# Residual sum, output split and value-weight splits moved in the opening; expert weights split in attention's last step; weighing by key tile

## The chip, the cores and the metric

The kernel runs on one core of a Trainium2 chip. The metric is device time in microseconds of one execution, lower is better. The core has TensorE (PE), VectorE (DVE), ScalarE (ACT), GpSimd (POOL) and SyncE (SP, which here only issues transfers); they run side by side, each in its own order, and meet through semaphores.

## What is computed

A gated cross-attention layer and a two-expert feed-forward, over x (16, 112, 512) and a context (16, 375, 256). The last 16 context rows of a batch ("extra rows", DCA) have a softmax of their own. Cut to what matters:

```
q = ln_head(layernorm(x) @ Wq + bq)            # 16 heads of 32
k = ln_head(y_main @ Wk + bk);  v = y_main @ Wv + bv      # 359 rows
k_dca = ln_head(y_dca @ Wkd + bkd);  v_dca = y_dca @ Wvd + bvd   # 16 rows
ctx = softmax(q k / sqrt(32)) v + softmax(q k_dca / sqrt(32)) v_dca
x = x + tanh(g_xattn) * (ctx @ Wo + bo)
e = argmax(x_n @ Wg)                           # 0 or 1 for each token
h0 = gelu(x_n @ W0a + b0a) @ W0b + b0b;  h1 = relu(x_n @ W1a + b1a) @ W1b + b1b
x = x + tanh(g_ffn) * (h0 where e == 0, h1 elsewhere)
```

## The kernel before

**Split weights.** A float32 product runs as three PE products of a high and a low part (hi*hi, hi*lo, lo*hi). ScalarE copies the high part (`hi`, L778; in the experts `high_weights`, L1664), VectorE subtracts it for the low part (`low`, L519; in the experts `split`, L1525, waiting on `w_hi` and counting up `w_lo`). One expert chunk is 128x1024 (512 KB); there are 16: `CHUNKS` 0 to 3 are the up weights of expert 0, 4 to 7 its down weights, 8 to 15 those of expert 1.

**Attention** (`attend`) handles a batch per step, in a pipeline: in step b the parts a (keys K2, values V0 to V2, first maxima of batch b+1), c (scores, exponentials, weighing of b), d (output product, residual, routing of b-1) and e (normalized rows xT, keys K0 and K1, queries Q of b+2) are interleaved. `run_steps` runs `opening` (step -2), `between(-1)`, step -1, `between(0)`, step 0, `between(1)`, then a hardware loop of six turns over two steps, then steps 13 to 16. Each engine has a `body` with its own written order, and works strictly in it.

A step's heads come in four groups of four. For a group PE makes three score tiles (`scores`, L1182; two banks in turn), ScalarE their exponentials p (`exps`, L859), and PE weighs the values (`weigh`, L1196), head by head over the key tiles 2, 0, 1, after a wait for all three exponentials. VectorE takes maxima (L608), `shifts` (L615) and the weighed sums (`context`, L624 to L629); ScalarE puts the shifts into qT (`shift_rows`, L850), for which PE waits ahead of the next group's scores.

GpSimd applies head norms to keys and queries (`affine`, L997 to L1008) and makes the low parts of stack_k and stack_q (L1017) once ScalarE has made the high ones (`high`, L828, which for a key tile waits until the tile before has left stack_k); SP then issues the transposed loads into kT and qT (L407). GpSimd also makes the residual row (`residual`, L1086: x plus the gated output bias). SP's `load(n)` (L380, L383) of x and context rows waits until residual n-2 has read its buffer. In `opening` and step -1 the weights arrive and are centred and split, the extra keys and values of all batches are made (`dca_...`), the output bias row is made from the value biases (L1284, L665), and `low("wo")` makes the output weight's low part. Step 0 begins on GpSimd with the bias product (L1094), the residual of batch 0 and `gaps(1)` (L1062, constants between the values of buffer 1), for which SP waits before it issues three expert chunks (L227) and its part of step 0.

**Experts** (`experts`) is a second block of instructions; all engines meet between the two. GpSimd makes constants (L1462 to L1473), PE counts tokens per expert (L1761), VectorE works out each token's `slot`, `low`, `hot` and `spot` (L1590 to L1603), PE's `rank` (L1774) turns that into token numbers, VectorE makes `index` (L1615), and GpSimd fetches tiles of 128 tokens in that order from DRAM (L1483). There are 15 tiles. For each: VectorE's statistics and norm (L1530, L1539), PE's transposes (L1747), `up` in two halves (L1722), bias, gelu, choose (L1563, L1678, L1570), transposes (L1757), high and low hidden parts (L1683, L1576), `down` (L1738), finish. PE's order is up(t), transposes of t+1, down(t-1), hidden transposes of t. The order of splits among VectorE's work for tile 0 is written out by hand. Chunks are staged in seven buffers (`w_raw` three, `w_more` four).

## Time and profile before

| | us |
|---|---|
| median of 3 runs | 851.13 |
| lowest, highest | 849.05, 851.4 |
| the profiled execution | 847.88 |
| its span, first to last instruction | 846.1 |

PE is busy 755.7 us of the span (89%), VectorE 587.2 (69%), GpSimd 494.8 (58%), ScalarE 410.7 (49%). A busy share is a mean over opening, loop and experts, which have different limits, so each stage is read for itself. Times below are microseconds from the span's start; a row of the timeline has start, duration, engine, line, operation, what is written and read, the count, and in brackets the idle time before it and the instruction that ended it. PEld is PE's weight load, SPq SyncE's queue.

### The profile page before, as it was taken

The page shows a single profiled execution, that of the slowest core. Times are in us where ns is not written, and L with a number is a line of the kernel's source. Part 1 is how long each engine was busy: PE and PEld are TensorE (multiplying, and loading weights), DVE is VectorE, ACT ScalarE, POOL GpSimd, SP SyncE. Part 2 cuts the span into 40 slices and gives each one's busy share as a digit, 9 for nine tenths or more (in the row PEclk, how much of TensorE's full clock was granted, in tenths as well). Part 3 has the DMA queues.
Part 4 walks back from the last instruction along what each step waited for, and adds up shares of the span by engine and source line. Part 5 has one row for each costly group of instructions (what it writes and reads, how often), then busy time and mean ns, then how long its engine had stood idle before and what let it go on. Part 6 is the DMA issues. An engine that isn't in the chain of part 4 may idle for free. (4 is left out here: it accounts for less than half of the span.)

```text
span 846.1 us, 16056 instructions
## 1 busy us (share of the span) xinstructions
PE 755.7 (89%) x4853; PEld 592.5 (70%) x4853; DVE 587.2 (69%) x1245; ACT 410.7 (49%) x834; POOL 494.8 (58%) x698
## 2 busy tenths in 40 slices
PE   1576779999999999999999999989575999999996
PEld 1354657777777777777777778767463887887885
DVE  7885576787787787787787877755279555655652
ACT  4464445756756656656656656633244222222221
POOL 1688686878888888878888888840131122322310
PEclk9879799999999999999999999989787899999999
DMA  6631743344344434433533534420072010101100
GB/s 198 196 99 35 168 102 68 73 108 80 84 98 78 96 90 77 106 86 74 111 86 74 112 86 76 83 59 12 19 279 99 13 36 28 50 27 39 50 26 25
DMA packets 149817, 69.96 MB, mean 83 GB/s; under 512 B 133679, under 2 KB 137775, under 8 KB 149777
## 3 DMA queue, kind: packets, MB, share of 16 engines
q1 hardware_dynamic: 147376, 62.11, 31.6%
q0 software_dynamic: 2400, 7.34, 2.6%
q8 instruction: 22, 0.36, 0.2%
q14 instruction: 19, 0.15, 0.1%
HBM read 29.82 MB, written 8.68 MB: 46 GB/s over the span
## 5 line engine op out<-in xcount | busy, mean ns | idle before, releaser
L608 DVE TENSOR_REDUCE peak<-top 112x24 f32<-112x384 f32 x256 | 130.4, 551 | 83.5 <-PE top L1165 83.1
L1196 PEld LDWEIGHTS pv_acc<-v,p 128*112 128x112 f32 (+1 forms) x1536 | 158.2, 180 | 19.1 <-issue 13.0
L1196 PE MATMUL pv_acc<-v,p 128*112 128x66 f32 (+2 forms) x1536 | 164.5, 265 | 5.3 <-DVE ctx_parts L625 3.1
L859 ACT ACTIVATE p<-score 128x448 f32<-128x448 f32 x192 | 97.0, 540 | 54.8 <-PE score L1182 51.2
L1502 POOL DMA_INDIRECT out<-x_tile,index x15 | 16.0, 1064 | 133.1 <-DVE x_tile L1583 133.1
L1722 PE MATMUL hidden<-up_split,xt_hi 128*128 (+1 forms) x240 | 79.8, 415 | 6.4 <-DVE down_split L1525 4.7
L1017 POOL TENSOR_TENSOR stack_k<-t_ka,stack_k 128x512 f16<-128x512 f32 (+1 forms) x48 | 57.9, 1207 | 35.0 <-ACT stack_k L828 34.9
L1738 PE MATMUL result<-down_split,h_hi 128*128 (+1 forms) x240 | 76.5, 400 | 1.1 <-DVE h_lo L1576 1.1
L1165 PE MATMUL top<-kT,qT 128*112 128x384 f16 x256 | 68.8, 341 | 5.6 <-DMA kT<-stack_k 2.3
L1002 POOL TENSOR_TENSOR t_ka<-t_kb,t_r 128x512 f32<-128x512 f32 x64 | 68.1, 1064 | 5.0
L1006 POOL TENSOR_TENSOR t_ka<-t_ka,row_kn_w 128x512 f32<-128x512 f32 (+1 forms) x48 | 67.0, 1395 | 3.8
L808 ACT ACTIVATE t_sq<-t_kb 128x512 f32<-128x512 f32 x64 | 40.2, 627 | 52.8 <-DVE t_kb L590 26.9
L1182 PE MATMUL score<-qT,kT 128*128 128x112 f16 x768 | 60.7, 216 | 3.7 <-ACT p L859 2.4
L1008 POOL TENSOR_TENSOR t_ka<-t_ka,row_kn_b 128x512 f32<-128x512 f32 (+1 forms) x48 | 61.4, 1278 | 3.8
L1182 PEld LDWEIGHTS score<-qT,kT 128*128 128x128 f16 x768 | 46.2, 104 | 24.5 <-ACT p L859 11.5
L1722 PEld LDWEIGHTS hidden<-up_split,xt_hi 128*128 128x128 f32 x240 | 46.1, 197 | 17.0 <-issue 7.0
L1678 ACT ACTIVATE up_and_gelu<-up_and_gelu,keep 128x512 f32<-128x512 f32 x30 | 21.7, 724 | 66.9 <-DVE up_and_gelu L1563 66.9
L598 DVE TENSOR_REDUCE t_r<-t_sq 128x16 f32<-128x512 f32 x64 | 43.3, 677 | 12.7 <-ACT t_sq L808 12.6
L1738 PEld LDWEIGHTS result<-down_split,h_hi 128*128 128x128 f32 x240 | 44.0, 188 | 10.8 <-issue 1.3
L850 ACT ACTIVATE qT<-work 8x448 f16<-8x448 f32 x64 | 34.4, 537 | 29.9 <-PE work L1172 29.1
L1722 PE MATMUL hidden<-up_split,xt_lo 128*128 (+1 forms) x120 | 48.7, 406 | 0.0
L1738 PE MATMUL result<-down_split,h_lo 128*128 (+1 forms) x120 | 47.4, 395 | 0.0
(237 smaller groups left out, 1759.3 us busy)
## 6 DMA issues: line engine op xcount, KB each, us to landing
y_raw<-in_ctxT SPq DMA_DIRECT2D x16, 375.0 KB, 3.8
x_raw<-in_x SPq DMA_DIRECT2D x16, 224.0 KB, 3.2
x_scratch<-x SPq DMA_DIRECT2D x16, 224.0 KB, 3.3
w_raw<-in_W0aT SPq DMA_DIRECT2D x3, 512.0 KB, 6.4
w_more<-in_W0bT SPq DMA_DIRECT2D x3, 512.0 KB, 5.7
vd_scratch<-vd SPq DMA_DIRECT2D x1, 1056.0 KB, 4.1
v<-vd_scratch SPq DMA_DIRECT2D x16, 66.0 KB, 2.2
w_raw<-in_Wq SPq DMA_DIRECT2D x1, 1024.0 KB, 7.3
```

Source lines behind the costliest of these rows:

```text
L598: link(nv.tensor_reduce(r[0:m, :], heads(sq[0:m, :]), AX.X, ALU.add))
L608: nv.tensor_reduce(peak[:, g % 2, 0:W // SEG, h], top[h % 2][0:T, 0:W].rearrange("t (s k) -> t s k", k=SEG), AX.X, ALU.max)\
L859: ns.activation(p[g % 2][k][:, :], score[(3 * g + k) % 2][:, 0:G * T], ACT.Exp, scale=SCALE).then_inc(s["exp_ready"], 1)
L1002: ng.tensor_tensor(heads(ka[0:m, :]), heads(kbs[k][0:m, :]), r.unsqueeze(2).to_broadcast([m, H, HD]), ALU.mult)\
L1006: link(ng.tensor_tensor(heads(ka[0:m, :]), heads(ka[0:m, :]), norms[kind + "_w"][0:m, :].unsqueeze(1).to_broadcast([m, H, HD]), ALU.mult))
L1008: ng.tensor_tensor(heads(ka[0:m, :]), heads(ka[0:m, :]), norms[kind + "_b"][0:m, :].unsqueeze(1).to_broadcast([m, H, HD]), ALU.add)\
L1017: ng.tensor_tensor(stacks[tile][0:m, :, at:at + HD], heads(ka[0:m, :]), stacks[tile][0:m, :, 0:HD], ALU.subtract).then_inc(s["low_ready"], 1)
L1165: nt.matmul(top[h % 2][0:T, 0:W], qT[par][:, G * g + h, :], kT[par][:, G * g + h, :], start=True, stop=True).then_inc(s["top_ready"], 1)
L1182: last = nt.matmul(score[(3 * g + k) % 2][:, h * T:(h + 1) * T], kT[st.parity][:, G * g + h, one(k, P)], qT[st.parity][:, G * g + h, :], s ...
L1196: last = nt.matmul(pv[0:T, h * VW:h * VW + width], p[g % 2][k][0:USED[k], cols], v[st.parity][0:USED[k], G * g + h, :], start=k == 2, stop ...
L1722: last = nt.matmul(hidden[j][:, :], (x_hi, x_lo)[x][:, k, :], pick(ups, e, y, k * F + j * HALF, HALF), start=m == 0, stop=m == len(parts) - 1)
L1738: last = nt.matmul(result[:, :], (h_hi, h_lo)[x][:, f, :], pick(downs, e, y, f * C, C), start=m == 0, stop=m == len(parts) - 1)
```

## The change

1. **Opening.** The loads of the two value weights, Wvd and Wv, go ahead of the extra rows on SP, their high parts ahead of the extra rows' on ScalarE, and their low parts from VectorE to GpSimd (`low_weight`). `low("wq")` moves ahead of the centring of Wkd. `low("wo")` moves from the middle to the end of step -1. Bias product and residual of batch 0 move on GpSimd from the start of step 0 to the middle of step -1.
2. **Key order.** Score tiles and exponentials are made in the order 2, 0, 1, and `weigh` runs key tile by key tile with a wait at each.
3. **Last step.** Chunks 0 to 3 are split in step 15, by `first_high` and `first_low`; SP loads chunks 3 to 6 there, each when a buffer is free.
4. **Experts.** The constants are made behind GpSimd's attention loop. `rank` comes ahead of the bias rows on PE. The order of the remaining splits is new, and PE waits for splits to 11 ahead of tile 1 and for all ahead of tile 2. The high chunks 12 to 15 go behind `high_hidden`.

The up weights' place lies over Wq, Wk and Wv, so `keep_awake` reads Wo instead of Wq. `knd` shares a buffer with `sqd`, which makes room for the constants.

Its core:

```diff
 RAWS = 3
+SPLIT_EARLY = 4
+LOADED_EARLY = 7
...
             yd = tb("yd", [P, KK, B, DCA])
-            kbd, sqd, knd = tb("d_kb", [P, C]), tb("d_sq", [P, C]), tb("d_kn", [P, C])
+            kbd, sqd = tb("d_kb", [P, C]), tb("d_sq", [P, C])
+            knd = sqd
...
                 fill("wkd", raw_of["wkd"], wide("Wkv_dca")[:, :, 0:C])
+                fill("wvd", raw_of["wvd"], wide("Wkv_dca")[:, :, C:2 * C])
+                fill("wv", raw_of["wv"], wide("Wv_heads"))
...
                 fill("bq", rows["bq"][:, :], spread(a["bq"]))
-                fill("wvd", raw_of["wvd"], wide("Wkv_dca")[:, :, C:2 * C])
...
                 fill("kd", kd_b[:, :], spread(a["kn_dca_b"]))
-                fill("wv", raw_of["wv"], wide("Wv_heads"))
...
                             load_raw(sp, a, n, raw, first_in)
+                    if b == B - 1:
+                        for n in range(RAWS, LOADED_EARLY):
+                            sp.wait_ge(first_lo, n - RAWS + 1)
+                            load_raw(sp, a, n, raw, first_in)
...
+                def first_low(n):
+                    dve.wait_ge(first_hi, n + 1)
+                    nv.tensor_tensor(ups[:, 0, 1, n * F:(n + 1) * F], raw[n % RAWS][:, :],
+                                     ups[:, 0, 0, n * F:(n + 1) * F], ALU.subtract).then_inc(first_lo, 1)
...
                         nv.tensor_tensor(rows["bo"][:, :], pb[:, :], rows["bo"][:, :], ALU.add).then_inc(bias_row, 1)
-                        low("wo")
...
                         shifts(st.b, 3)
+                        if is_step(st, B - 1):
+                            first_low(0)
                         context(st.b, 1)
+                        if is_step(st, B - 1):
+                            first_low(1)
+                            first_low(2)
...
                         context(st.b, 2)
+                        if is_step(st, B - 1):
+                            first_low(3)
...
                         head_var(m, "K1")
+                    if is_step(st, -1):
+                        low("wo")
...
                     add_bias(st, 0, "K0")
+                    low("wq")
...
                     head_var(0, "K0")
-                    low("wq")
...
                     head_var(0, "Q")
-                    low("wvd")
...
                         dca_take(0)
-                        low("wv")
...
                     at_least(act, s["pv_ready"], b * NG + (g - 1))
-                    for k in tiles:
-                        n = b * (3 * NG) + (3 * g + k)
+                    for turn in tiles:
+                        n = b * (3 * NG) + (3 * g + turn)
                         act.wait_ge(s["score_ready"], n + 1)
-                        ns.activation(p[g % 2][k][:, :], score[(3 * g + k) % 2][:, 0:G * T],
+                        ns.activation(p[g % 2][KEY_ORDER[turn]][:, :], score[(3 * g + turn) % 2][:, 0:G * T],
...
+                def first_high(n):
+                    act.wait_ge(first_in[n % RAWS], 16 * (n // RAWS + 1))
+                    ns.activation(ups[:, 0, 0, n * F:(n + 1) * F], raw[n % RAWS][:, :], ACT.Copy)\
+                        .then_inc(first_hi, 1)
...
                         shift_rows(st, "mt1", 1)
+                    if is_step(st, B - 1):
+                        act.wait_ge(s["score_ready"], st.b * (3 * NG) + 1)
+                        first_high(0)
+                        first_high(1)
...
                         guess(m, "K0")
+                    if is_step(st, B - 1):
+                        first_high(2)
...
                         shift_rows(st, "mt3", 3)
+                    if is_step(st, B - 1):
+                        first_high(3)
...
                     square(st, 0, "K0")
+                    hi("wvd")
+                    hi("wv")
...
                     guess(0, "K0")
-                    hi("wvd")
...
                     high(0, "K0")
-                    hi("wv")
...
                                        kdT[:, :, one(n, DCA)]).then_inc(s["kd_copied"], 1)
+                        pool.wait_ge(bias_row, 1)
+                        pool.wait_ge(tanhs, 1)
+                        ng.tensor_tensor(rows["bo"][:, :], rows["bo"][:, :], gates[:, 0:1].to_broadcast([P, C]),
+                                         ALU.mult).then_inc(bo_ready, 1)
+                        pool.wait_ge(bo_ready, 1)
+                        residual(0, 0)
...
+                def low_weight(name):
+                    pool.wait_ge(loaded[name], 16)
+                    pool.wait_ge(hi_done[name], 1)
+                    ng.tensor_tensor(target[name][1][:, :, :], source[name], target[name][0][:, :, :],
+                                     ALU.subtract).then_inc(lo_done[name], 1)
...
                     context_low(0, 0)
+                    low_weight("wvd")
+                    low_weight("wv")
...
                         pool.wait_ge(lo_done["wv"], 1)
-                        pool.wait_ge(bias_row, 1)
-                        pool.wait_ge(tanhs, 1)
-                        ng.tensor_tensor(rows["bo"][:, :], rows["bo"][:, :], gates[:, 0:1].to_broadcast([P, C]),
-                                         ALU.mult).then_inc(bo_ready, 1)
-                        pool.wait_ge(bo_ready, 1)
-                        residual(0, 0)
...
+                ng.affine_select(out=tri[:, :], in_=tri[:, :], compare_op=ALU.is_gt, fill=0.0, base=0,
+                                 pattern=[[1, T]], channel_multiplier=-1).then_inc(route_consts, 2)
...
-                    for k in tiles:
-                        n = st.b * (3 * NG) + (3 * g + k)
+                    for turn in tiles:
+                        n, k = st.b * (3 * NG) + (3 * g + turn), KEY_ORDER[turn]
...
                         for h in range(G):
-                            last = nt.matmul(score[(3 * g + k) % 2][:, h * T:(h + 1) * T],
+                            last = nt.matmul(score[(3 * g + turn) % 2][:, h * T:(h + 1) * T],
...
-                    pe.wait_ge(s["exp_ready"], st.b * (3 * NG) + 3 * (g + 1))
...
                         pe.wait_ge(vd_in[st.parity], transfers(st.b, st.parity, 1))
-                    for h in range(G):
-                        cols = slice(h * T, (h + 1) * T)
-                        for k, v, width in ((2, v_last, VW), (0, v_first, HD + 1), (1, v_mid, HD + 1)):
-                            last = nt.matmul(pv[0:T, h * VW:h * VW + width], p[g % 2][k][0:USED[k], cols],
-                                             v[st.parity][0:USED[k], G * g + h, :], start=k == 2, stop=k == 1)
+                    for turn, (k, v, width) in enumerate(((2, v_last, VW), (0, v_first, HD + 1), (1, v_mid, HD + 1))):
+                        pe.wait_ge(s["exp_ready"], st.b * (3 * NG) + (3 * g + turn + 1))
+                        for h in range(G):
+                            last = nt.matmul(pv[0:T, h * VW:h * VW + width], p[g % 2][k][0:USED[k], one(h, T)],
+                                             v[st.parity][0:USED[k], G * g + h, :], start=turn == 0 and h == 0, stop=turn == 2,
+                                             skip_group_check=True)
...
                     sp.dma_start(up_b[:, e, :], a[f"b{e}a"]).then_inc(s["rows_in"], 16)
-                for n in range(RAWS, len(CHUNKS)):
+                for n in range(LOADED_EARLY, len(CHUNKS)):
                     e, kind, k = CHUNKS[n]
-                    if n >= RING:
-                        sp.wait_ge(s["w_lo"], n - RING + 1)
+                    if n >= SPLIT_EARLY + RING:
...
                 def split(n):
-                    dve.wait_ge(s["w_hi"], n + 1)
+                    dve.wait_ge(s["w_hi"], n - SPLIT_EARLY + 1)
...
-                split(0)
-                dve.wait_ge(s["consts"], 8)
+                dve.wait_ge(route_consts, 8)
...
-                split(1)
-                split(2)
+                split(4)
...
                 base(0)
-                split(5)
                 low_tokens(0)
-                for n in range(6, 8):
-                    split(n)
+                split(7)
...
                     if t == 0:
-                        for n in range(8, 11):
+                        for n in range(8, 10):
...
                     if t == 0:
-                        split(11)
+                        split(10)
...
                     if t == 0:
-                        for n in range(12, 16):
-                            split(n)
+                        split(11)
...
                         low_hidden(t, j)
+                    if t == 0:
+                        for n in range(12, 16):
+                            split(n)
...
                 act.preload_act_table_set("gelu_and_others")
-                for n in range(10):
+                for n in range(SPLIT_EARLY, 11):
...
                 high_tokens(0)
-                for n in range(10, 12):
-                    high_weights(n)
+                high_weights(11)
...
                     gelu(t, 1)
+                    high_hidden(t, 0)
+                    high_hidden(t, 1)
...
                             high_weights(n)
-                    high_hidden(t, 0)
-                    high_hidden(t, 1)
...
                 def split_done(last):
-                    pe.wait_ge(s["w_lo"], last)
+                    pe.wait_ge(s["w_lo"], last - SPLIT_EARLY)
...
-                            split_done(k + 1)
...
+                pe.wait_ge(route_consts, 8)
...
                 nt.matmul(count[0:T, 0:B], tri[:, :], mask[:, :], start=False, stop=True).then_inc(s["counted"], 1)
+                for b in range(B):
+                    if b % 4 == 0:
+                        pe.wait_ge(s["spotted"], b // 4 + 1)
+                    last = nt.matmul(rank[:, 0:TILES], spot[:, b, :], hot[:, b, :], start=b == 0, stop=b == B - 1)
+                last.then_inc(s["ranked"], 1)
...
                     last.then_inc(s["rows_made"], 1)
-                for b in range(B):
-                    if b % 4 == 0:
-                        pe.wait_ge(s["spotted"], b // 4 + 1)
-                    last = nt.matmul(rank[:, 0:TILES], spot[:, b, :], hot[:, b, :], start=b == 0, stop=b == B - 1)
-                last.then_inc(s["ranked"], 1)
-                pe.wait_ge(s["w_hi"], 1)
```

On GpSimd, in the middle of step -1, before. L1008 ends the affine of K2, L1017 is its low part, L1040 puts the extra keys into kT, L997 to L1008 behind it are the affine of K0 of batch 1.

```order
L1008 TENSOR_TENSOR t_ka<-t_ka,row_kn_b 112x512 [waits pool_own2]
L1023 TENSOR_TENSOR y_lo<-y_raw,y_hi 128x750 [waits y_hi_ready]
L1017 TENSOR_TENSOR stack_k<-t_ka,stack_k 112x16x32 [waits high_ready]
L1040 COPY kT<-kdT 128x16x16 [waits pre_kept,low_ready]
L997 TENSOR_TENSOR t_newton<-t_y 128x16 [waits rsqrt_ready]
```

The same place now:

```order
L1048 TENSOR_TENSOR t_ka<-t_ka,row_kn_b 112x512 [waits pool_own2]
L1063 TENSOR_TENSOR y_lo<-y_raw,y_hi 128x750 [waits y_hi_ready]
L1057 TENSOR_TENSOR stack_k<-t_ka,stack_k 112x16x32 [waits high_ready]
L1080 COPY kT<-kdT 128x16x16 [waits pre_kept,low_ready]
L1084 TENSOR_TENSOR row_bo<-row_bo,gates 128x512 [waits tanhs_ready,bias_row_ready]
L1141 TENSOR_TENSOR xb<-x_raw,row_bo 112x512 [waits x_in0,bo_ready]
L1037 TENSOR_TENSOR t_newton<-t_y 128x16 [waits rsqrt_ready]
```

Bias product and residual stand two affines earlier; before, they stood right ahead of the value memsets of `gaps(1)`.

On ScalarE, groups 2 and 3 of the last attention step, before (`qT` is `shift_rows`):

```order
L850 ACTIVATE qT<-work 8x448 [waits work_ready2]
L859 ACTIVATE p<-score 128x448 [waits score_ready,pv_ready]
L859 ACTIVATE p<-score 128x448 [waits score_ready] x2
L850 ACTIVATE qT<-work 8x448 [waits work_ready2]
L859 ACTIVATE p<-score 128x448 [waits score_ready,pv_ready]
```

The same place now:

```order
L876 ACTIVATE qT<-work 8x448 [waits work_ready2]
L885 ACTIVATE p<-score 128x448 [waits score_ready,pv_ready]
L885 ACTIVATE p<-score 128x448 [waits score_ready] x2
L904 ACTIVATE up_split<-w_raw 128x1024 [waits w_in2]
L876 ACTIVATE qT<-work 8x448 [waits work_ready2]
L904 ACTIVATE up_split<-w_raw 128x1024 [waits w_in0]
L885 ACTIVATE p<-score 128x448 [waits score_ready,pv_ready]
```

High parts 2 and 3 stand between the exponentials of groups 2 and 3.

On VectorE, from the end of the routing work to the first token tile's norm, before (L1530 is the first instruction that needs a fetched tile):

```order
L1525 TENSOR_TENSOR up_split<-w_raw,up_split 128x1024 [waits w_hi,own_v3]
L1525 TENSOR_TENSOR up_split<-w_raw,up_split 128x1024 [waits w_hi]
L1615 TENSOR_SCALAR index<-rank 128x15 [waits ranked]
L1436 TENSOR_LOAD first_total [waits chosen]
L1436 ISA x2
L1525 TENSOR_TENSOR up_split<-w_more,up_split 128x1024 [waits w_hi]
L1525 TENSOR_TENSOR down_split<-w_more,down_split 128x1024 [waits w_hi]
L1622 COPY up_rows<-hidden 128x512 [waits rows_made] x2
L1622 COPY up_rows<-turned_h 128x512 [waits rows_made] x2
L1530 BN_STATS tile_bn<-x_tile 128x6 [waits x1_tile_in0]
```

The same place now:

```order
L1576 TENSOR_TENSOR down_split<-w_raw,down_split 128x1024 [waits w_hi,own_v3]
L1664 TENSOR_SCALAR index<-rank 128x15 [waits ranked]
L1500 TENSOR_LOAD first_total [waits chosen]
L1500 ISA x2
L1576 TENSOR_TENSOR down_split<-w_raw,down_split 128x1024 [waits w_hi] x2
L1671 COPY up_rows<-hidden 128x512 [waits rows_made] x2
L1671 COPY up_rows<-turned_h 128x512 [waits rows_made] x2
L1581 BN_STATS tile_bn<-x_tile 128x6 [waits x1_tile_in0]
```

One split instead of two stands ahead of index, and two (5 and 6) ahead of the first tile's statistics.

## Rows read from the trace of the kernel before

**Rows 1.** Busy time by stretch; the row of names tells the columns.

```profile
core 0: us, PE busy (x) PEld busy (x) DVE busy (x) ACT busy (x) POOL busy (x), PEclk, DMA share, GB/s
0.00:130.00 130.00, 80.97 (x419) 59.28 (x420) 93.77 (x179) 63.08 (x125) 84.44 (x114) 0.87 0.52 130
130.00:550.00 420.00, 413.92 (x3080) 323.79 (x3080) 325.75 (x764) 266.49 (x585) 342.79 (x455) 1.00 0.41 88
...
610.00:655.00 45.00, 26.64 (x129) 22.09 (x130) 35.28 (x57) 20.93 (x23) 13.89 (x28) 0.77 0.52 181
```

**Rows 2.** Waits of SP's queue, 0 to 130: total, times, longest us.

```profile
SPq L90 <- POOL xb L1086: 13.7, 1, 13.7
```

**Rows 3.** Timeline, step 0, several engines.

```profile
85.53 6.67 SPq L407 DMA_TRANSPOSE kT<-stack_k  x1
...
85.65 0.69 DVE L568 BATCH_NORM_STATS2 bn<-x_raw 112x6 f32<-112x512 f32 x1 [6.31 <-DMA x_raw<-in_x]
...
89.72 0.53 PE L1172 MATMUL work<-identf,peak 112*8 112x112 f32 x2 [4.81 <-ACT v L867]
...
90.19 4.69 PE L1196 MATMUL pv_acc<-v,p 128*112 128x66 f32 x24
...
96.15 0.63 ACT L828 ACTIVATE stack_k<-t_ka 128x512 f16<-128x512 f32 x1
...
96.86 1.17 POOL L1017 TENSOR_TENSOR stack_k<-t_ka,stack_k 128x512 f16<-128x512 f32 x1 [3.62 <-ACT stack_k L828]
```

**Rows 4.** The transposed loads of L407, 0 to 140, issue to landing.

```profile
DMA to landing us min/median/max: 4.0/4.2/10.2
```

**Rows 5.** The chain of waits, experts: start us, us, what.

```profile
614.07 0.18 DVE slot L1590
...
620.03 2.25 DVE up_split L1525 x2
622.31 0.18 DVE index L1615
...
623.48 6.95 DMA x_tile<-x_scratch,index
...
649.85 4.55 DVE down_split L1525 x4
...
654.71 8.40 PE hidden L1722 x24
...
670.01 5.59 PE hidden L1722 x24
```

**Rows 6.** Timeline, start of the experts, several engines.

```profile
610.57 0.24 POOL L1462 IOTA place<- 112x128 f32 x1 [47.50 <-POOLq L373]
...
611.82 0.61 PE L1761 MATMUL count<-mask_before,ones 112*128 112x17 f32 x2 [5.57 <-POOL tri L1473]
...
615.20 1.06 ACT L1664 ACTIVATE up_split<-w_more 128x1024 fp32r<-128x1024 f32 x1 [0.41 <-DMA w_more<-in_W0aT]
```

**Rows 7.** Timeline, last attention step, VectorE and ScalarE.

```profile
589.29 0.20 DVE L624 RECIPROCAL inv<-pv_acc 112x8 f32<-112x8 f32 x1
...
592.97 0.98 ACT L859 ACTIVATE p<-score 128x448 f32<-128x448 f32 x2 [2.33 <-PE score L1182]
```

**Rows 8.** Transfers issued 610 to 632: count, KB each, median us to landing.

```profile
w_more<-in_W0aT SPq DMA_DIRECT2D x1, 512.0 KB, 3.7
```

**Rows 9.** Timeline of PE's weight loads, one loop step.

```profile
299.85 2.44 PEld L1196 LDWEIGHTS pv_acc<-v,p 128*112 128x112 f32 x24 [0.19 <-issue]
302.14 0.49 PEld L1182 LDWEIGHTS score<-qT,kT 128*128 128x128 f16 x8
...
313.24 2.43 PEld L1196 LDWEIGHTS pv_acc<-v,p 128*112 128x112 f32 x24 [0.30 <-ACT p L859]
```

**Rows 10.** Timeline, step -1, VectorE and GpSimd.

```profile
61.11 3.93 DVE L519 TENSOR_TENSOR wo_lo<-raw_wo,wo_hi 128x2048 fp32r<-128x2048 f32 x1
...
62.85 3.22 POOL L1017 TENSOR_TENSOR stack_k<-t_ka,stack_k 112x512 f16<-112x512 f32 x1
```

78 lines of the change are left out of this document (42 added, 36 removed).

## Prediction

> **What bounds the kernel now.** I read the busy time by stretch first [rows 1]. From 130 to 550 us PE is busy 413.92 of 420 us at the full clock: there the kernel is bound by TensorE, and only its gaps (6.1 us) can go. In the first 130 us PE is busy 80.97 us, from 610 to 655 us it is busy 26.64 of 45. These two passages hold 49 and 18 us of idle TensorE, and the change is worth what it takes out of them.
>
> Then I read each passage engine by engine. In the opening SP waits 13.7 us, in one piece, for GpSimd's residual sum before it may load the x and context rows of batch 2 [rows 2]. VectorE has its row statistics of that batch at 85.65 after 6.31 us idle on the load. ScalarE has the row centring, which needs them, queued ahead of the last value tile, and so PE sits 4.81 us until 89.72; the weighing at 90.19 then takes 4.69 us, where the loop needs 2.44 of weight loads for one [rows 3, 9]. Behind this stands a second limit. The transposed load of K0, issued at 85.53, takes 10.2 us to land instead of the usual 4.2 [rows 3, 4]; three expert weight loads (1.5 MB) and the x and context rows (0.6 MB) are issued just ahead of it. ScalarE may refill stack_k only after that landing, about 95.7, and does at 96.15; GpSimd follows at 96.86 after 3.62 idle [rows 3], with its affine work for K2 and for batch 2 behind it.
>
> In the passage to the experts I read the chain of waits [rows 5]: slot at 614.07, index at 622.31 right behind two weight splits (2.25 for both), the fetch issued at 623.48 and landed 6.95 later, at 630.45. From there VectorE is the bound: eleven splits, numbers 5 to 15, lie between that landing and up product 1, which PE starts at 654.71, and the chain runs into it from the last four of them, 4.55 us together. This product takes 8.40 us, the next one 5.59 [rows 5].
>
> **The change part by part.** All sums are made against the profiled execution, 847.88 us, of which the span is 846.1 and 1.8 lies outside; it is 3.25 under the median of 851.13, and I carry the difference over to the median.
>
> *Constants, rank, index.* Seven GpSimd instructions from 610.57 on move behind the attention loop, where GpSimd is idle for 47.50 us [rows 6]: hidden. PE's two count matmuls (611.82, 0.61 for them) can start about 610.6, and split 0 no longer stands between table load and slot. So slot starts about 611.6, 2.5 earlier. Ahead of index stands one split instead of two: 1.1 more. The rank matmuls, now ahead of the bias rows, end with the last spots and bind nothing. Index comes at 618.7: -3.6. The fetch keeps its 1.2 to issue and 6.95 to land, since about as many weight loads (three) run beside it as before.
>
> *Splits.* Of the eleven ahead of up product 1 five stay (7 to 11): 5 and 6 now run before the landing, 12 to 15 go behind the low hidden parts. Six times 1.14 [rows 5] is 6.8 off VectorE's queue. Together -10.4. What is late next: PE's transposes of tile 2 wait for norm 2, which now stands behind splits 12 to 15. Up product 1 would start about 644.3 and end at 649.9 if it takes 5.59; four splits, two low hidden parts, statistics and a bias from 644.3 on bring norm 2 to about 651.5. That gives back some 1.6. Against it, product 1 took 2.8 us more than product 2, at the lower of PE's two clocks; with 10 us less idle time ahead some of this comes back, none to all. I give back 0.4: **-10.0**, bounds -7 (the fetch lands no earlier, splits alone) and -13 (the whole 2.8 comes back).
>
> *Last attention step.* Four high parts (1.06 each by [rows 6]) on ScalarE and four low parts on VectorE come in, and four loads on SP, each behind a low part, ahead of the store of batch 14, which nobody awaits soon. High parts 0 and 1 fall where ScalarE waits for scores. Low part 0 stands ahead of context 1, which starts at 589.29 now [rows 7], so weighing 2 starts 1.1 later. High part 3 stands ahead of the last exponentials (592.97), and its load is only issued when low part 0 is done, about 590.5. With 3.7 to land [rows 8] and 1.06 of work they start at 595.3, +2.3. The weighing by key tile takes most of it back: its first two thirds (1.6 of 2.44) no longer wait for the third exponential. I take **+0.5**, bounds -0.5 and +2.5 (the whole delay and a little).
>
> *The loop.* Every weighing runs key by key, with a wait at each. Gain: weighing 3 waits for its last exponential; its weight loads idle 0.30 where others show 0.19 [rows 9]; 0.11 times 13 steps is 1.4. Cost: two breaks in each of 64 weighings, in the loop with a register instruction. No row shows a break inside a weighing. The lowest price is that behind one: two register instructions and a wait stand there, and the scores' weight loads follow at 302.14, which is the run's own pitch (24 from 299.85, 0.095 each), so zero. The highest is the 0.19 ahead of a weighing's first load. The zero row is nearer, since there too both sides are ready and follow directly. **-1.4**, bounds -1.4 and +24.
>
> *The opening.* GpSimd gets two low parts of 128x1024; at 1.17 for 128x512 [rows 3] that is 2.3 each, where it waits for column and norm loads. It may end up to 1 us late for K0, as ScalarE's high parts of the same weights also stand ahead of the extra rows now; VectorE loses two splits of 1.14, which are worth something only where it isn't waiting for GpSimd. The two loads, 1 MB, are put ahead of the extra rows on SP, whose high part comes later on ScalarE anyway. I count this 0, bounds -1 and +1.
> The residual sum and its row product (1.2 each by the same row) move to where GpSimd next waits for ScalarE's guess for K0: hidden. The batch 2 loads go out some 13 us earlier, and the 4.81 and the slow half of the weighing (2.2) could go, 7.0. But K0's landing is next. GpSimd's value memsets now wait for the output split at VectorE's end of the step, and SP's weight loads wait for the memsets, so they and K0's load start only 0.5 to 1 earlier. Of the 6.0 us by which K0 landed late, 0.6 of 2.1 MB make 1.7. K0 then lands 2.5 earlier and stack_k and what hangs on it move by that, plus 0.5 since the output split no longer stands ahead of the low x rows: **-3.0**, bounds 0 (K0 as late as before) and -7.
>
> On this split the rows show a collision: while it ran, from 61.11 for 3.93 us against 2.25 for as many elements elsewhere, GpSimd's low part took 3.22 against 1.17 [rows 10]. The Trainium skill, SBUF — State Buffer, "SBUF: two separate sides", says that VectorE and GpSimd share one pair of ports under an exclusive lock, which speaks against work moved between the two: the split takes its 2 us of GpSimd with it, from the K2 low part to the Q affine, ahead of the memsets. By that rule the opening is the 3.0 above; if they did not block each other it would be 5.0. The trace agrees with the rule, by 3.22 against 1.17.
>
> Sum: -10.0 + 0.5 - 1.4 - 3.0 = **-13.9**. That is 834.0 for an execution like the profiled one and 837.2 on the median.
>
> **The rivals.** (a) *All stalls go*: the opening gives 7, the passage 13, the rest as above: -20.9, about 830. For it: both places have matmuls at the low clock; against it: K0's load hangs on the memsets. (b) *New waits eat into it*: high part 3 costs its whole 2.5, and the fetch, beside the loads of chunks 11 to 13, lands no earlier (-7.0): with the loop and the opening -8.9, about 842. For it: ScalarE works in order, and the load can't be issued sooner. (c) *The residual edit does nothing*: K0 binds as before, opening 0, sum -10.9, about 840. (d) *Slower*: each added break stops the weight loads for the 0.19 seen ahead of a weighing; 128 times is 24.3, the sum +10.4 and about 861. It decides from 0.11 a break (13.9 over 128). Against it stands the zero row.
>
> **How the numbers follow.** Forecast 0.55, (a) 0.16, (b) 0.13, (c) 0.09, (d) 0.05, and 0.02 for (b) with a dear fraction of (d), which comes out near no change. The range for 8 in 10 reaches from (a) to (b) with 0.02 a break: 829.5 to 845; (d) stays out. A measurement of this kernel tells 0.3%, 2.6 us, from no change. Faster by more than that 0.92, within 0.03, slower 0.05.
>
> **What would show it.** Right: slot 1 us behind the experts' start, index 7 behind slot; up product 1 some 10 us earlier, released by split 11; tile 2's transposes waiting for norm 2; ScalarE waiting some 3 us for a weight load ahead of the last exponentials; no wait of VectorE on batch 2's rows, none of 4.81 on PE, and GpSimd's stack_k of batch 1 near 94. In the loop PE's idle share stays as it is; more idle ahead of or inside the weighings is (d). Wrong: a fetch that lands near 630, K0 landing near 95.7, or a last step longer by more than 2.5.

## The result and the profile after

| | before | after |
|---|---|---|
| median, 22 runs each, us | 848.31 | 843.95 |
| lowest, highest | 846.79, 851.57 | 840.83, 849.48 |
| the profiled execution | 847.88 | 845.36 |
| its span | 846.1 | 843.6 |

The ratio is 0.995, 95% interval 0.9938 to 0.9962. The change gains 4.4 us; 13.9 were forecast. The two profiled executions differ by 2.5 us; the one of after began its work 1.6 us later, and without that they differ by 4.1, about as the medians do. The busy time by stretch of the changed kernel, which answers to [rows 1]:

```profile
0.00:130.00 130.00, 79.07 (x406) 56.10 (x407) 91.09 (x174) 60.92 (x119) 88.32 (x115) 0.91 0.52 130
130.00:550.00 420.00, 415.57 (x3067) 323.52 (x3066) 324.91 (x762) 264.90 (x583) 340.40 (x450) 1.00 0.42 87
...
610.00:655.00 45.00, 31.27 (x136) 27.01 (x137) 31.27 (x57) 16.84 (x19) 12.64 (x21) 0.71 0.41 140
```

The passage to the experts holds 4.6 us less idle time of PE; the opening holds 1.9 more. I cut each execution at four places that every trace shows: ScalarE's first high part of x rows (x_hi), weighing 0 of batch 1, weighing 3 of batch 14, and the last sum of the mask. Before x_hi stand only the first loads; over all executions it came anywhere from 12.5 to 14.2, so it is left out. It was 12.57 before and 14.15 after.

| us between cuts | opening | loop | last step | tail | ratio to before, 95% |
|---|---|---|---|---|---|
| before | 117.34 | 441.86 | 36.23 | 238.10 | 1 |
| after | 120.26 | 440.84 | 36.20 | 232.15 | 0.9950 (0.9938-0.9962) |
| a_undone | 116.30 | 441.94 | 39.54 | 232.05 | 0.9919 (0.9893-0.9946) |
| b_undone | 120.47 | 440.99 | 36.18 | 232.06 | 0.9959 (0.9938-0.9980) |
| c_undone | 118.19 | 439.83 | 39.06 | 232.14 | 0.9969 (0.9957-0.9981) |
| rank_behind | 119.64 | 441.93 | 39.54 | 233.48 | 0.9960 (0.9936-0.9984) |
| loads_only | 116.73 | 441.19 | 37.44 | 232.20 | 0.9926 (0.9902-0.9950) |
| dve_order | 119.39 | 441.94 | 39.54 | 232.12 | 0.9932 (0.9909-0.9954) |
| last_quiet | 118.11 | 439.82 | 35.79 | 232.15 | 0.9923 (0.9894-0.9953) |
| warm_rank | 119.80 | 441.04 | 37.47 | 232.21 | 0.9929 (0.9900-0.9959) |
| warm_ends | 120.00 | 441.95 | 37.10 | 228.55 | 0.9888 (0.9867-0.9910) |
| joined | 116.97 | 442.13 | 35.76 | 232.17 | 0.9902 (0.9883-0.9922) |
| joined_warm | 118.87 | 441.16 | 34.43 | 229.50 | 0.9839 (0.9824-0.9855) |
| ab_undone | 116.67 | 439.98 | 36.22 | 232.08 | 0.9928 (0.9904-0.9953) |
| k0_free | 113.40 | 440.92 | 35.52 | 232.01 | 0.9868 (0.9847-0.9889) |
| k0_free_res | 118.87 | 440.80 | 35.83 | 232.07 | 0.9893 (0.9874-0.9913) |
| all_three | 111.73 | 441.82 | 33.32 | 228.52 | 0.9790 (0.9769-0.9812) |

The rows under "after" are the experiments of the next section. The intervals are 0.2 to 0.6% wide, so a part worth 1 us is told by its stretch of the trace, not by the median. A stretch of a single execution has its own spread: with the same code there, the opening took 116.97 in joined and 118.87 in joined_warm, 113.40 in k0_free and 111.73 in all_three. And the kernels were measured in groups. In that of loads_only, dve_order, last_quiet and warm_rank all four ratios are 0.992 to 0.993, warm_rank's too, whose tail is that of the changed kernel; among themselves their medians are 843.78 to 845.15, against 843.95 for the changed kernel.

**The opening** is where 2.9 us were lost. GpSimd and VectorE (timelines) before:

```profile
21.16 1.22 DVE L503 TENSOR_TENSOR raw_wkd<-raw_wkd,mean 128x1024 f32<-128x1024 f32 x1
26.13 1.19 POOL L997 TENSOR_TENSOR t_newton<-t_y 128x16 f32<-128x16 f32 x1
33.67 1.17 POOL L1017 TENSOR_TENSOR stack_k<-t_ka,stack_k 128x512 f16<-128x512 f32 x1 [1.25 <-ACT stack_k L828]
```

And of the changed kernel:

```profile
23.66 3.02 POOL L1124 TENSOR_TENSOR wvd_lo<-raw_wvd,wvd_hi 128x1024 fp32r<-128x1024 f32 x1 [12.86 <-ACT wvd_hi L804]
26.63 2.37 POOL L1124 TENSOR_TENSOR wv_lo<-raw_wv,wv_hi 128x1024 fp32r<-128x1024 f32 x1
26.75 3.33 DVE L518 TENSOR_TENSOR raw_wkd<-raw_wkd,mean 128x1024 f32<-128x1024 f32 x1
31.67 1.15 POOL L1037 TENSOR_TENSOR t_newton<-t_y 128x16 f32<-128x16 f32 x1 [1.52 <-ACT t_y L841]
39.03 1.16 POOL L1057 TENSOR_TENSOR stack_k<-t_ka,stack_k 128x512 f16<-128x512 f32 x1 [1.12 <-ACT stack_k L854]
```

The two low parts take 5.4 us together, and K0's first sum (`t_newton`) starts behind them at 31.67, after 1.52 us of waiting for ScalarE's guess, which hangs on VectorE's variance. Before, GpSimd began that sum at 26.13. VectorE's centring, run beside the second low part and ahead of that variance, takes 3.33 us where it took 1.22. The output split, in its new place, falls on GpSimd's Q affine, which took 1.27 us before (timelines of VectorE and GpSimd):

```profile
81.23 2.28 DVE L534 TENSOR_TENSOR wo_lo<-raw_wo,wo_hi 128x2048 fp32r<-128x2048 f32 x1
81.37 3.30 POOL L1046 TENSOR_TENSOR t_ka<-t_ka,row_qn_w 112x512 f32<-112x512 f32 x1
```

K0 of batch 1 and what hangs on it, which answers to [rows 3, 4] (timeline, and the landing of that transposed load):

```profile
88.70 0.49 PE L1185 MATMUL work<-wv_hi,y_hi 128*112 128x512 f32 x1 [1.93 <-ACT v L893]
88.93 5.70 SPq L418 DMA_TRANSPOSE kT<-stack_k  x1
...
91.95 3.02 PE L1259 MATMUL pv_acc<-v,p 128*112 128x66 f32 x24
...
98.28 0.63 ACT L854 ACTIVATE stack_k<-t_ka 128x512 f16<-128x512 f32 x1 [2.10 <-DMA kT<-stack_k]
98.99 1.16 POOL L1057 TENSOR_TENSOR stack_k<-t_ka,stack_k 128x512 f16<-128x512 f32 x1 [3.91 <-ACT stack_k L854]
```

```profile
DMA to landing us min/median/max: 9.3/9.3/9.3
```

The wait of 4.81 on PE has become 1.93 and the first weighing takes 3.02 instead of 4.69, as the residual edit should bring. But ScalarE now stands at 98.28 waiting for K0's landing, and GpSimd behind it.

**The last step** (timeline):

```profile
594.67 2.54 PE L1259 MATMUL pv_acc<-v,p 128*112 128x66 f32 x24 [1.35 <-DVE ctx_parts L640]
...
597.78 1.06 ACT L904 ACTIVATE up_split<-w_raw 128x1024 fp32r<-128x1024 f32 x1 [2.67 <-DMA w_raw<-in_W0aT]
598.87 1.61 ACT L885 ACTIVATE p<-score 128x448 f32<-128x448 f32 x3
```

**The passage** (timeline), against [rows 5, 6] and, for PE, these rows of before:

```profile
612.93 3.48 PE L1768 MATMUL hidden<-identf,up_b 128*128 128x128 f32 x16
616.25 1.95 PE L1768 MATMUL turned_h<-identf,up_b 128*128 128x128 f32 x16
618.03 3.64 PE L1774 MATMUL rank<-hot,up_and_gelu 112*128 112x15 f32 x32
```

Now:

```profile
614.06 0.58 PE L1808 MATMUL count<-mask_before,ones 112*128 112x17 f32 x2 [4.36 <-PEq L384]
615.13 0.37 DVE L1640 TENSOR_SCALAR slot<-mask 112x16 f32<-112x16 f32 x1 [3.52 <-PE count L1809]
618.68 7.01 PE L1813 MATMUL rank<-hot,up_and_gelu 112*128 112x15 f32 x32 [3.67 <-DVE up_and_gelu L1653]
625.73 0.17 DVE L1664 TENSOR_SCALAR index<-rank 128x15 uint32<-128x15 f32 x1 [3.22 <-PE rank L1813]
632.31 0.69 DVE L1581 BATCH_NORM_STATS2 tile_bn<-x_tile 128x6 f32<-128x512 f32 x1 [0.64 <-DMA x_tile<-x_scratch,index]
...
635.98 0.55 DVE L1590 TENSOR_SCALAR xn_tile<-x_tile,tile_mv,tile_rstd 128x512 f32<-128x512 f32 x1 [2.57 <-POOL tile_rstd L1549]
...
651.54 1.22 PE L1769 MATMUL hidden<-up_split,xt_hi 128*128 x2 [0.88 <-DVE up_split L1576]
...
660.31 0.66 PE L1794 MATMUL turned_x<-identf,xn_tile 128*128 128x128 f32 x4 [0.82 <-DVE xn_tile L1590]
```

Slot comes 1.1 behind the experts' start (614.0), as forecast. The rank matmuls take 7.01 us where they took 3.64, at the lower clock level (0.22 each against 0.11), and index comes 11.7 behind the start, as late as before (622.31 - 610.54 = 11.8). Up product 1 starts 37.5 behind the start, where it was 44.2.

### The profile page after: what moved, and what is told of

Read it like the earlier page. It is cut to its first block and busy times, and to the rows that moved or that the text cites. A ratio compares the mean times of both kernels' runs of the same rounds, so it can differ in the third digit from the quotient of the medians.

```text
span 843.6 us, 16099 instructions
## 1 busy us (share of the span) xinstructions
PE 759.0 (90%) x4853; PEld 592.6 (70%) x4853; DVE 586.5 (70%) x1243; ACT 410.6 (49%) x834; POOL 499.9 (59%) x700
## 5 line engine op out<-in xcount | busy, mean ns | idle before, releaser
L1259 PEld LDWEIGHTS pv_acc<-v,p 128*112 128x112 f32 (+1 forms) x1536 | 156.2, 178 | 17.0 <-DVE ctx_parts L640 10.1
L1057 POOL TENSOR_TENSOR stack_k<-t_ka,stack_k 128x512 f16<-128x512 f32 (+1 forms) x48 | 55.8, 1162 | 36.2 <-ACT stack_k L854 36.1
```

Source lines behind the costliest of these rows:

```text
L1057: ng.tensor_tensor(stacks[tile][0:m, :, at:at + HD], heads(ka[0:m, :]), stacks[tile][0:m, :, 0:HD], ALU.subtract).then_inc(s["low_ready"], 1)
L1259: last = nt.matmul(pv[0:T, h * VW:h * VW + width], p[g % 2][k][0:USED[k], one(h, T)], v[st.parity][0:USED[k], G * g + h, :], start=turn == ...
```

## The experiments

Each is the changed kernel with the edit shown. The expectations count the last step from "weighing 0 of the last batch"; the figures in them (36.2, 39.5, 35.8) are counted from weighing 3 of batch 14, as in the table.

**a_undone.** All edits to the value weights' loads, high and low parts are taken back; GpSimd's two calls become VectorE's two in their old places.

```
-                    low_weight("wvd")
-                    low_weight("wv")
...
+                    low("wvd")
...
+                        low("wv")
```

> The changed kernel with the value-weight edits of the opening taken back: the two loads stand behind the norm rows again, ScalarE's high parts and VectorE's three low parts (wq, wvd, wv) stand where they stood, GpSimd makes none. Theory: these edits cost the opening most of what the trace shows, with K0's key work 5.4 us later (stack_k at 39.03 against 33.67) and still 4.0 later at 62; without them the kernel is 2 to 4 us faster than the changed one, 840 to 842, and the first key stack is filled near 33.7. Rival: the late start is taken up by the residual edit anyway (K0 of batch 1 binds by its late landing whatever comes before), and the time stays within 1 us of the changed kernel.

The theory held in the main: the opening is 4.0 us shorter than after's, the first stack_k is at 34.91, and the median is 842.41, 2.8 under that of b_undone beside it. The last step took 39.54 in this execution, which hides it in the span: PE's weighing 2 ran at the lower clock, behind the same 1.35 us wait as above (timeline):

```profile
590.49 3.84 PE L1259 MATMUL pv_acc<-v,p 128*112 128x66 f32 x24 [1.35 <-DVE ctx_parts L640]
593.48 1.06 ACT L906 ACTIVATE up_split<-w_raw 128x1024 fp32r<-128x1024 f32 x1 [2.55 <-DMA w_raw<-in_W0aT]
```

**b_undone.** Residual and output split in their old places; on VectorE:

```
                         nv.tensor_tensor(rows["bo"][:, :], pb[:, :], rows["bo"][:, :], ALU.add).then_inc(bias_row, 1)
+                        low("wo")
...
-                    if is_step(st, -1):
-                        low("wo")
```

> The changed kernel with the residual sum and the output split back in their old places. Theory: the residual edit is the one that gains in the opening (the loads of batch 2 go out 11.6 us earlier, the wait of 4.8 us on PE is gone, weighing 0 of batch 0 starts only 1.8 late where the work before it was 4.0 late), so without it the kernel is 1.5 to 3 us slower, 845.5 to 847. Rival: the transposed load of K0 binds as before and the edit is worth nothing, within 0.7 us of the changed kernel.

The rival held: opening 120.47 against 120.26, and the ratio, 0.8 us worse, lies within after's interval.

**c_undone.** The old weighing.

```
-KEY_ORDER = [2, 0, 1]
+KEY_ORDER = [0, 1, 2]
-                        pe.wait_ge(s["exp_ready"], st.b * (3 * NG) + (3 * g + turn + 1))
+                    pe.wait_ge(s["exp_ready"], st.b * (3 * NG) + 3 * (g + 1))
```

> The changed kernel with the old weighing: head by head, one wait for all three exponentials, key tiles in their old order. Theory: in the loop the step lasts 32.25 us either way, so only the last two steps gain, where the trace shows 0.95 us up to the third weighing of the last batch and 1.07 more at its last: the kernel is 1.5 to 2 us slower, 845.5 to 846. Rival: the breaks inside the weighings cost something that the shorter wait covers, and the old form is as fast or faster, 842 to 844.

Thirteen steps, weighing 0 of batch 1 to that of batch 14, take 418.86 here (549.73 - 130.87), 418.91 after, 418.98 before: in the loop the two forms cost the same, and neither rival (d)'s 24 us nor the forecast 1.4 is there. The median, 845.97, is where the theory had it, 0.2% worse by ratio, but the profiled execution can't show that it is the step's end, since its last step fell into the lower clock.

**rank_behind.** The loop of the rank matmuls stands behind that of the bias rows again.

```
                     last.then_inc(s["rows_made"], 1)
+                for b in range(B):
...
+                last.then_inc(s["ranked"], 1)
```

> The changed kernel with the 16 rank matmuls behind the bias rows again, as they stood. Theory: ahead of the bias rows they come straight after an idle stretch and run at the lower granted clock, 7.01 us where they took 3.64; behind 5.4 us of bias rows, which run while VectorE makes the spots, they take 3.6 and end 1.5 to 3 us earlier, the fetch is issued by as much earlier and the kernel is 1.5 to 2.5 us faster, 841.5 to 842.5. Rival: the bias rows, themselves at the lower clock, hold the rank matmuls up until about 621.5, the index comes no earlier, and the time stays within 0.7 us.

The rank matmuls take 3.64 again, yet index comes only 0.3 earlier (11.4 behind the start), since the bias rows ahead waited 1.57 for their load (timeline of PE):

```profile
619.46 3.53 PE L1815 MATMUL hidden<-identf,up_b 128*128 128x128 f32 x16 [1.57 <-DMA up_b<-in_b1a]
624.61 3.64 PE L1821 MATMUL rank<-hot,up_and_gelu 112*128 112x15 f32 x32
```

The fetch, issued 1.2 later as always, landed 8.6 behind index instead of 6.6, and the tail is 1.3 longer. Why it landed later isn't settled. The forecast gain did not come: the old order brings the rank matmuls back to the full clock, but puts the bias rows and their wait ahead of them.

**loads_only.** As a_undone, but the two loads keep their new place; against a_undone:

```
                 fill("wkd", raw_of["wkd"], wide("Wkv_dca")[:, :, 0:C])
+                fill("wvd", raw_of["wvd"], wide("Wkv_dca")[:, :, C:2 * C])
+                fill("wv", raw_of["wv"], wide("Wv_heads"))
```

> The changed kernel in whose opening only the order of the loads is the new one (the two value weights ahead of the extra rows); ScalarE, VectorE and GpSimd work in their old order and VectorE makes both low parts. Theory: the loads' order is nearly free; what costs is GpSimd's two low parts and what collides with them, so the first three key stacks come within 1 us of the kernel with all of these edits undone (34.91, 51.92 and 64.07 there), and the time is 2 us under the changed kernel. Rival: the megabyte ahead of the extra rows is what holds up the key work, and the first key stack still comes past 37.

First stack_k 21.49 behind x_hi, where after has 24.88 and a_undone 22.04: the loads cost nothing, the low parts on GpSimd cost 3.4. The forecast 2 us are not in the median: it is 844.04, that of dve_order beside it, whose opening was 2.7 longer, is 844.07.

**dve_order.** VectorE's `low("wq")` behind the centring and the variance again; GpSimd keeps the low parts.

```
-                    low("wq")
                     center_weight("wkd")
                     head_var(0, "K0")
+                    low("wq")
```

> The changed kernel with one call on VectorE put back: the low part of the query weights behind the centring of wkd and K0's variance, as before; GpSimd still makes both low parts. Theory: the centring then runs about 22 to 25 us, mostly ahead of GpSimd's first low part at 23.7, and K0's variance follows 2.3 us earlier than in the changed kernel, so the first key stack comes near 36, and the time falls by 1 us or so. Rival: GpSimd is the one that is late, since its own two low parts end at 29.0 and a small sum at 30.2, so K0's work on it moves by no more than the 1.5 us that it waited, and the time is the same within 0.7 us.

The rival held: the first stack_k is only 0.4 earlier behind x_hi. ScalarE had K0's guess at 26.7, GpSimd took it at 31.2, the end of its own queue (timeline of GpSimd):

```profile
23.62 2.52 POOL L1124 TENSOR_TENSOR wvd_lo<-raw_wvd,wvd_hi 128x1024 fp32r<-128x1024 f32 x1 [14.15 <-ACT wvd_hi L804]
26.10 4.49 POOL L1124 TENSOR_TENSOR wv_lo<-raw_wv,wv_hi 128x1024 fp32r<-128x1024 f32 x1
30.56 0.65 POOL L1132 TENSOR_TENSOR bv_cols<-bv_cols,bvd_cols 128x4 f32<-128x4 f32 x1
31.16 1.19 POOL L1037 TENSOR_TENSOR t_newton<-t_y 128x16 f32<-128x16 f32 x1
```

**last_quiet.** Two calls of the last step moved.

```
-                            first_low(0)
                         context(st.b, 1)
                         if is_step(st, B - 1):
+                            first_low(0)
                             first_low(1)
...
-                        first_high(3)
...
                         exps(st.b, 3, (2,))
+                    if is_step(st, B - 1):
+                        first_high(3)
```

> The changed kernel with two calls of the last attention step moved: low part 0 of the first up weights goes behind context 1, high part 3 behind the last exponentials. Theory: the 1.35 us wait ahead of weighing 2 falls to 0.34 and ScalarE no longer waits 2.6 us for a load ahead of the last exponentials; with less idle time the granted clock stays high through weighing 2 (it took 3.84 and 3.71 us in two executions, 2.54 in others). From weighing 0 of the last batch to the last mask it takes 34.5 to 35.5 where the changed kernel and its neighbours took 36.2 to 39.5; the time falls by 1.5 to 2.5 us. Rival: the step's end is set by the output product, whose clock falls in any case, and the time is the same within 0.7.

Last step 35.79, and 35.5 to 35.8 in the four executions of kernels that have this edit without idle matmuls there (34.4 and 33.3 in the two with them); in the ten of the changed kernel and its variants without it, 36.2 in three and 37.1 to 39.5 in seven. Where the clock stays up it gains 0.4 us. In four of the seven the clock fell in weighing 2, behind the 1.35 us wait, in c_undone in weighing 3; in loads_only and warm_rank (37.4, 37.5) it fell right behind weighing 1, ahead of anything that this edit touches. So up to 3.7 us are gained where it would have fallen at the wait; that the edit prevents this is argued from six executions in which it did not fall there, and its median, 843.78, is only 0.3 under dve_order's.

**warm_rank.** Eight idle matmuls between count and rank.

```
+                for n in range(8):
+                    nt.matmul(result[:, :], ups[:, 0, 0, 0:P], ups[:, 0, 0, 0:HALF], start=True, stop=True)
```

> The changed kernel with eight idle matmuls of 128 by 512 added on PE between the count and the rank matmuls, where PE waits for the spots. Theory: the rank matmuls took 7.01 us because PE had stood idle ahead of them and ran at the lower clock; after 4 us of idle matmuls they run at the full clock and take 3.6 or less, index comes 2.5 to 4 us earlier and the time falls by 2 to 3 us. Rival: the fetch behind it is bound by the weight loads beside it, lands when it did, and the time is the same within 0.7 us; or the clock stays low all the same and the rank matmuls keep their 7.

The second rival held, and the tail is unchanged; the ratio, 1.8 us better than after's, shows nothing of the edit (timeline of PE):

```profile
615.78 3.76 PE L1811 MATMUL result<-up_split 128*128 128x512 f32 x8
619.62 7.01 PE L1815 MATMUL rank<-hot,up_and_gelu 112*128 112x15 f32 x32
```

**warm_ends.** Idle matmuls from the last weighing on.

```
+                def fill_in(n):
+                    for i in range(n):
+                        nt.matmul(score[0][0:T, :], x_hi[:, i % KC, :], w["wo"][0][:, i % KC, :],
+                                  start=True, stop=True)
```

It is called with 4 behind the last weighing, 6 ahead of the output product and 18 behind it; 14 more stand between count and rank.

> The changed kernel with idle matmuls of 512 columns on PE wherever it waits around the end of attention: 4 behind the last weighing, 6 ahead of the output product, 18 behind it, 14 between count and rank. Theory: the granted clock falls when PE stands idle and the rank matmuls, of 15 columns each, never bring it back; held busy from the last weighing on, PE is at the full clock, the output product takes some 3 us instead of 4.5 to 5.3 and the rank matmuls 3.65 instead of 7.01. From last mask to the end 232.15 becomes 228.5 to 229.5, the time falls by 3 to 5 us. Rival: eight idle matmuls did not raise the clock, and here too it is low whenever the rank matmuls come, whatever runs ahead of them: 232 as before, and the time is the same.

PE never stands for more than 0.32 us from there to rank, and the rank matmuls run at the full clock (timelines of PE and VectorE):

```profile
610.54 4.34 PE L1274 MATMUL score<-wo_hi,x_hi 128*112 128x512 f32 x18
615.21 0.37 PE L1819 MATMUL count<-mask_before,ones 112*128 112x17 f32 x2 [0.32 <-PEq L384]
...
615.62 3.44 PE L1822 MATMUL result<-up_split 128*128 128x512 f32 x14
619.35 3.74 PE L1826 MATMUL rank<-hot,up_and_gelu 112*128 112x15 f32 x32 [0.30 <-DVE up_and_gelu L1664]
```

```profile
623.13 0.17 DVE L1675 TENSOR_SCALAR index<-rank 128x15 uint32<-128x15 f32 x1
```

The tail is 228.55, 3.6 shorter. That is the 3.3 us of the rank matmuls and little else, and it is the forecast's missing 3.6 of index. The median, 840.69, is 3.3 under the changed kernel's. In this execution the clock had fallen in weighing 2 all the same (last step 37.10), ahead of the first idle matmul.

**joined.** loads_only and last_quiet in one.

```
-                    low_weight("wvd")
-                    low_weight("wv")
...
-                        first_high(3)
...
+                        first_high(3)
```

> The changed kernel with what cost it time taken out: VectorE makes the low parts of the value weights (loads in the new order), and the last attention step has low part 0 behind context 1 and high part 3 behind the last exponentials. Theory: the two gains add: first key stack about 21.5 after the first x_hi instead of 24.9, last step 35.8 from weighing 0 to the last mask instead of 36.2 to 39.5, and 232.15 behind it; a span of 835 to 837 and a time 3.5 to 5 us under the changed kernel. Rival: the opening's gain is absorbed by step 0, where K0's transposed load binds, and only the last step's 1 to 2 us are left.

Opening and last step are those of the two parts; the median is 842.16, 1.8 under the changed kernel's, and 0.5% by ratio, some 4 us, where 3.5 to 5 were forecast. The span (841.0) held a loop of 442.13, the top of its spread of 2.3 us, and a start of 13.97, so the theory's 835 to 837 did not come.

**joined_warm.** joined and warm_ends in one.

```
                         mix(st, 1)
+                    if is_step(st, B):
+                        fill_in(18)
```

> Both of the two kernels above in one: the joined one with the idle matmuls at the end of attention. Theory: they add, 6.5 to 9 us under the changed kernel, 835 to 838. Rival: the idle matmuls cost as much clock later as they save, and it is no faster than the joined kernel.

Ratio 0.9839, 836.0 us, 6.1 under joined and 7.9 under the changed kernel: they add, as forecast.

**ab_undone.** Both edits of the opening undone; against a_undone:

```
-                        residual(0, 0)
...
                         pool.wait_ge(lo_done["wv"], 1)
+                        residual(0, 0)
```

> The changed kernel with both edits of the opening undone, the value weights' and the residual's: what is left is the weighing by key tile, the last step and the experts. Against the kernel with only the value weights' edits undone this gives the residual edit by itself. Theory: it gains 1 to 2 us, as weighing 0 of batch 1 stands 116.3 behind the first x_hi with it (117.34 before the change); here it should stand about 117.3 to 118, and the time be 1 to 2 us above that kernel. Rival: the residual edit is worth nothing, as K0's landing binds, and both come out alike.

Opening 116.67 against 116.30 of a_undone, where 1 to 2 us were forecast: the residual edit alone is worth 0.4 us, as little as in b_undone (0.2) and less than the spread of the opening between executions. The medians, 843.28 and 842.41, have intervals too wide to tell more. In a_undone K0's load is issued at 86.18 and takes 9.1 us to land; here, with the loads of batch 2 just ahead of it, it is issued at 85.71 and takes 9.5. ScalarE refills the stack at 95.38 in the one and at 95.33 in the other.

**k0_free.** On joined, SP's block for the first step moves behind K0's load.

```
-                    if b == 0:
+                    if b == 1:
                         sp.wait_ge(consts2, 4)
                         dca_values(1, 1)
```

> The joined kernel with SP's block of loads for the first step (the wait for GpSimd's value memsets, the value rows of batch 1, the three expert weights) put ahead of step 1 instead of step 0, so that the transposed load of K0 is issued as soon as its stack is ready. Theory: this load, issued near 86 behind all of that and landing 9.2 to 10.2 us later, is what bounds step 0; issued near 77 and alone it lands near 81, ScalarE and GpSimd refill the stack 10 us earlier, and weighing 0 of batch 1 comes 3 to 6 us earlier (113 to 114 behind the first x_hi instead of 117), the time falls by as much. Rival: GpSimd's own chain of small sums behind it is the bound all the same; then the refill is earlier but the weighing moves by less than 1 us.

K0's load is issued at 75.91, lands 4.3 us later, and no longer makes anyone wait; the refill comes at 91.38 instead of 95 to 98 (timelines of SP's queue and ScalarE, and the landing):

```profile
75.91 1.73 SPq L418 DMA_TRANSPOSE kT<-stack_k  x1
...
91.38 0.63 ACT L855 ACTIVATE stack_k<-t_ka 128x512 f16<-128x512 f32 x1
```

```profile
DMA to landing us min/median/max: 4.3/4.3/4.3
```

The opening is 3.6 us shorter than joined's, the median 4.7 (842.16 to 837.45). Issue, landing and gain are those of the theory. The refill is not 10 us earlier but 4.5 (95.83 in joined): it now waits for its turn in ScalarE's order. The edit takes two things from in front of the load, the wait for the memsets and the 1.5 MB, and no run parts them.

**k0_free_res.** k0_free with residual and output split in their old places.

```
-                        residual(0, 0)
...
                         pool.wait_ge(lo_done["wv"], 1)
+                        residual(0, 0)
```

> The same with the residual sum and the output split put back where they stood before the change. Theory: with K0's load no longer binding, the late loads of batch 2 are the next limit, and the residual edit now earns what it could not before: this kernel is 2 to 5 us slower than the one above. Rival: the residual edit is worth nothing in either case and the two are within 0.7 us.

The theory held: the opening is 5.5 us longer, the median 2.7 (837.45 to 840.14). SP waits for the residual until 85.80 and issues K0's load only at 86.70, behind it. That load lands 5.5 later, at 92.16, and nobody waits for it; what is late are the rows of batch 2 (timelines of VectorE and ScalarE):

```profile
88.43 0.69 DVE L583 BATCH_NORM_STATS2 bn<-x_raw 112x6 f32<-112x512 f32 x1 [6.02 <-DMA x_raw<-in_x]
...
97.95 0.63 ACT L854 ACTIVATE stack_k<-t_ka 128x512 f16<-128x512 f32 x1
```

The two waits, for the residual and for the memsets (with the weight loads behind them), stand in one queue, a row apart: taking away the first alone gained 0.4, and with the second gone it is worth 2.7.

**all_three.** k0_free and the idle matmuls.

```
-                    if b == 0:
+                    if b == 1:
...
+                        fill_in(18)
```

> The kernel with K0's load freed and the idle matmuls at the end of attention. Theory: the gains add to the 836.0 of the joined kernel with idle matmuls: 831 to 834. Rival: no faster than 836.

830.96 us, as forecast; 0.979 (0.9769 to 0.9812): below before by 2.1%, with an interval from 1.9 to 2.3, and below the changed kernel by 1.6 points.

## Why the prediction was wrong

The time lies in the range (829.5 to 845), the sign was right, and the size was not: 4.4 us for 13.9. That the time lies in the range is luck. The range was reckoned from 851.13, the median of three runs; the 22 runs of before have 848.31, and of the gains that the range allows, 6.1 to 21.6, the smallest is above 4.4. By the forecast's own steps, with the profiled pair:

- **The passage, -10.0, measured -5.9** (tail 238.10 to 232.15). The step that failed is "the rank matmuls, now ahead of the bias rows, end with the last spots and bind nothing", and with it the -3.6 for index. It put no price on them. Before, they took 3.64 at 2.4 GHz, behind some 5 us of bias rows in which the clock had risen. Without these PE comes from an idle stretch at 1.2 GHz, the rank matmuls take 7.01, and index gains nothing. warm_ends gives back the 3.6. The splits' -6.8 came out at -5.0 (landing to up product 1, 24.3 before, 19.2 after): the five splits stand there as said, but 0.8 of it went into a longer wait for GpSimd, which now makes tile 0's deviation behind its fifth fetch (2.57 against 1.80), and the rest into small waits of VectorE. In turn the fetch landed 6.6 behind index where I had 8.15, and 0.7 of what up product 1 had gained was lost behind it, where the forecast gave back 0.4. Slot at 1.1 and tile 2's transposes waiting for norm 2 held.
- **The opening, -3.0, measured +2.9.** Two terms failed. The value weights on GpSimd, "2.3 each, where it waits for column and norm loads", priced at 0 with bounds -1 and +1, took 2.4 to 4.5 each and held the first stack_k up by 3.4. The whole opening took 118.1 to 120.5 in eight executions with them and 116.3 to 118.9 in five without (means 119.5 and 117.1, the k0 runs left aside): 2.4 us. The 2.3 was right for one alone (2.37 is the lowest here); beside VectorE's work it is too low, at 3.02 and 4.49, and VectorE was held up too. And that GpSimd waits until 25.4 for the columns is no cover for work that can't start before 23.7. The second is the landing of K0 "2.5 earlier". It was issued no earlier (0.5 to 1 was forecast; behind x_hi, 73.3 in a_undone and 73.1 in ab_undone), as the output split fell on GpSimd's Q affine (3.30 us for 1.27) just ahead of the memsets. With 0.6 MB less ahead of it, it landed in 8.8 to 9.3 us where kernels with the old order took 9.5 to 10.2: 0.4 to 0.9 in like pairs, not 1.7. So rival (c) was the true one for this edit, at 0.4 us by itself, and k0_free shows the reason it gave. What is left of the 5.9 between forecast and measurement, about 1 us, is within the spread of the opening.
- **The collision.** The Trainium skill, SBUF — State Buffer, "SBUF: two separate sides", has VectorE, when its instruction has two inputs in SBUF, and GpSimd take turns at one pair of ports. The runs agree: 3.33 for 1.22 on VectorE beside GpSimd's low part, 3.30 for 1.27 on GpSimd beside the output split. I applied it to the split alone, and not to the two low parts. The Trainium skill, GPSIMD Engine Reference, "4.1 Engine selection", puts such work on VectorE since GpSimd is about half as fast in it; the lowest row here agrees, 2.37 against 1.22.
- **The loop, -1.4, measured 0** over thirteen steps of 32.2 us. The added breaks cost nothing, as priced, but taking away the 0.11 of idle time ahead of a weighing's loads gained nothing. What holds the step at 32.2 us is not shown.
- **The last step, +0.5, measured 0.0** in the profiled execution, with the stall where I put it (2.67 for a load). What I left out is the clock: seven of ten executions of this step lost 0.9 to 3.3 us more, five of them from weighing 2 or 3 on, two already behind weighing 1.

Of the signs that the forecast named, three failed: index 7 behind slot (10.6), up product 1 some 10 us earlier (3.2, or 6.7 from the experts' start), stack_k of batch 1 near 94 (98.99). The others came as said. Of the signs of being wrong, K0's late landing appeared, at 98.2 (95.7 was named; the work began 1.6 later).

## What to carry to other kernels

A duration belongs to the state its row was taken in: before a matmul is moved ahead of the work that kept PE busy, look at the granted clock behind that work. An engine's idle time ahead of a wait is cover only from the moment the moved work's inputs are there until the wait ends. Where two waits stand in one queue, removing one shows nothing until the other is gone; the experiment is to remove both.
